# Idle fp16 matmuls in every step of an LSTM decoder

## The diff under test

In every decoder step TensorE runs three more matmuls after the recurrent ones, and three between the seed and the recurrent ones (two in a step that has a feed-forward matmul), each of 384 columns in fp16, with the identity as weights and a part of the decoder's weights as moving data; six run ahead of the first step. They write columns 128 to 511 of the bank p_small, which nothing reads. The centred tokens of the feed-forward part move from p_small to the bank p_x1.

```diff
--- before.py
+++ after.py
@@ -729,7 +729,7 @@
                     mm(p_t[0:D, 0:CC], A("Wo"), hist[:, :]).then_inc(S["f_mm"], 1)
                 elif u == 2:
                     pe.wait_ge(S["h2"], k + 1)
-                    mm(p_small[:, 0:CC], Bc("center"), h2[:, :]).then_inc(S["fcen"], 1)
+                    mm(p_x1[:, 0:CC], Bc("center"), h2[:, :]).then_inc(S["fcen"], 1)
                 elif u == 3:
                     pe.wait_ge(S["fsq"], k + 1)
                     mm(p_a[:, 0:1], sq[:, :], Bc("mean")[:, 0:1]).then_inc(S["fvar"], 1)
@@ -753,14 +753,23 @@
                     pe.wait_ge(S["at"], k + 1)
                     pe.transpose(p_x1[:, CC:2 * CC], parts[:, :], A("ident")).then_inc(S["ab_mm"], 1)
 
+            MLP_SLOTS = (1, 2, 3, 6, 7, 8, 9, 11, 12, 13)
+
+            def busy(n):
+
+                for _ in range(n):
+                    mm(p_small[:, 128:512], ident16[:, :], Ua[:, 1024:1408])
+
             def dec_body(k, behind, extra={}):
                 for u in range(CH_T):
                     seed(lambda part: zcs[part][:, :], k * CH_T + (T + u))
                     if behind:
                         mlp(u, k - 1)
+                    busy(2 if behind and u in MLP_SLOTS else 3)
                     if u in extra:
                         extra[u]()
                     recur(0, 2, k * CH_T + (T + u), 0)
+                    busy(3)
 
 
             rivals = wrow[0:1, :].rearrange("p (h t b) -> p h t b", h=2, b=B)
@@ -772,6 +781,7 @@
                                         A("ident", 1)[:, 0:1])
                 last.then_inc(S["wc_mm"], 1)
 
+            busy(6)
             dec_body(0, False)
             with pe.Fori(1, CHUNKS - 1) as k:
                 dec_body(k, True)
@@ -926,8 +936,8 @@
 
                 if u == 1:
                     act.wait_ge(S["fcen"], k + 1)
-                    act.activation(sq[:, :], p_small[0:D, 0:CC], ACT.Square).then_inc(S["fsq"], 1)
-                    act.copy(cen[:, :], p_small[0:D, 0:CC]).then_inc(S["cenc"], 1)
+                    act.activation(sq[:, :], p_x1[0:D, 0:CC], ACT.Square).then_inc(S["fsq"], 1)
+                    act.copy(cen[:, :], p_x1[0:D, 0:CC]).then_inc(S["cenc"], 1)
                 elif u == 7:
                     act.wait_ge(S["u_mm"], 2 * k + 2)
                     act.activation(usq[:, :], p_b[:, 0:256], ACT.Square).then_inc(S["usq"], 1)
```

## The program it belongs to

```python
def step(carry, xw):
    h, c = carry
    z = xw + h @ U                      # U: 128 x 512, batch of 8
    i, f, g, o = jnp.split(z, 4, axis=-1)
    i, f, g, o = sigmoid(i), sigmoid(f), tanh(g), sigmoid(o)
    c = f * c + i * g
    h = o * jnp.tanh(c)
    return (h, c), h
...
rep = jnp.broadcast_to(latent[:, None, :], (8, 192, 256))
dec = _lstm(rep @ Wd + bd, Ud, return_sequences=True)
h = h + dec @ Wo + bo
...
x = layernorm(h)
y = gelu(x @ w1 + b1) @ w2 + b2         # times x @ wr + br, for the chosen tokens
```

## The kernel as it stood

| | us |
|---|---|
| median of three runs (lowest, highest) | 740.0 (739.51, 741.07) |
| the profiled execution | 737.75 |
| its span in the profile | 735.9 |
| TensorE busy, matmuls | 548.2 (74%) |
| VectorE busy | 500.2 (68%) |
| ScalarE busy | 314.9 (43%) |
| mean granted TensorE clock | 0.545 |

### One profiled run, no edit

The page is one execution under the profiler, slowest core; times in us unless marked ns, Lnnn a source line. Parts: engine busy times, 40 slices in busy tenths (PEclk is TensorE's granted clock), DMA queues, the critical chain, the costliest instruction groups (busy, mean ns, idle before and its releaser), DMA issues.

```text
span 735.9 us, 29166 instructions
## 1 busy us (share of the span) xinstructions
PE 548.2 (74%) x10334; PEld 458.6 (62%) x10334; DVE 500.2 (68%) x3749; ACT 314.9 (43%) x1954; POOL 79.0 (11%) x251
## 2 busy tenths in 40 slices
PE   6996768888888888888886566776776777677763
PEld 5765657777777777777775455555565555555542
DVE  5774777777777777777776556565665666566564
ACT  3675445555555555555554233333333333333320
POOL 7755000000000000000000010011011011101101
PEclk9997555555555555555555555555555555555555
DMA  8990000000000000000000000000000000000000
GB/s 326 399 367 1 2 3 3 2 0 0 0 0 0 0 0 0 0 0 0 0 2 2 1 2 1 0 0 0 0 0 0 0 0 0 0 0 0 1 1 22
DMA packets 5455, 20.92 MB, mean 28 GB/s; under 512 B 2593, under 2 KB 2595, under 8 KB 3238
## 3 DMA queue, kind: packets, MB, share of 16 engines
q1 hardware_dynamic: 3846, 19.64, 6.9%
q0 software_dynamic: 768, 0.53, 0.2%
q10 hardware_dynamic: 800, 0.20, 0.1%
HBM read 19.98 MB, written 0.39 MB: 28 GB/s over the span
## 4 chain that ended last, share of the span: by engine, by line
issue 85%; PE 6%; POOL 5%; DVE 2%; DMA 1%; POOLq 1%; ACT 1%; SPq 0%; DVEq 0%
POOL rt L452 2%; PE p_b L464 1%; PE p_a L464 1%; PE zA L464 1%; POOL ru L452 1%; PE p_x L464 1%; POOL rstd L452 1%; DMA X<-xg 1%; PE zB L464 1%; DVE qsum L964 1%; POOLq L451 1%; PE p_x L512 0%; DVE beats L1273 0%; PE p_small L464 0%; ACT qk L801 0%
## 5 line engine op out<-in xcount | busy, mean ns | idle before, releaser
L912 ACT ACTIVATE p_x<-G 128x8 f32<-128x8 f32 x576 | 103.8, 180 | 218.8 <-DVE G L1150 218.8
L464 PE MATMUL zA<-ha,Ua 128*128 128x8 f16 x1152 | 113.3, 174 | 75.6 <-DVE ha L1163 72.1
L1163 DVE TENSOR_TENSOR ha<-osc,p_x 128x8 f16<-128x8 f32 x576 | 93.2, 162 | 94.3 <-ACT p_x L912 94.2
L1144 DVE SCALAR_TENSOR_TENSOR prod<-G 128x16 f32<-128x16 f32 x576 | 101.2, 176 | 79.8 <-ACT G L906 77.2
L464 PEld LDWEIGHTS zA<-ha,Ua 128*128 128x128 f16 x1152 | 81.0, 104 | 114.9 <-DVE ha L1163 108.0
L906 ACT ACTIVATE G<-zA 128x24 f32<-128x24 f32 x384 | 73.2, 191 | 128.2 <-PE zA L464 126.8
L464 PE MATMUL zA<-ha,Ul 128*128 128x8 f16 x1152 | 105.7, 168 | 0.0
L1150 DVE SCALAR_TENSOR_TENSOR G<-prod 128x8 f32<-128x8 f32 x576 | 95.8, 166 | 6.6
L1156 DVE TENSOR_SCALAR osc<-G 128x8 f32<-128x8 f32 x576 | 94.1, 163 | 0.0
L464 PE MATMUL zA<-hb,Ua 128*128 128x8 f16 x1152 | 92.8, 174 | 0.5 <-DVE hb L1169 0.2
L464 PEld LDWEIGHTS zA<-ha,Ul 128*128 128x128 f16 x1152 | 85.4, 108 | 0.0
(11 more groups left out here) (255 smaller groups left out, 1544.3 us busy)
## 6 DMA issues: line engine op xcount, KB each, us to landing
X<-xg SPq DMA_DIRECT2D x8, 1024.0 KB, 12.4
XT<-xt SPq DMA_DIRECT2D x8, 1024.0 KB, 14.4
ca<-packa SPq DMA_DIRECT2D x1, 1024.0 KB, 17.3
ca<-packa SPq DMA_DIRECT2D x1, 978.5 KB, 16.2
ca<-packa SPq DMA_DIRECT2D x1, 264.5 KB, 2.8
emb<-table,hidx POOLq DMA_INDIRECT x16
out<-fin SPq DMA_DIRECT2D x2, 96.0 KB, 1.9
out<-fin ACTq DMA_DIRECT2D x2, 96.0 KB, 1.9
```

The costliest lines, as they stand in the source:

```text
L464: return pe.matmul(o, l, r, start=start, stop=stop, skip_group_check=True)
L912: act.activation(tc[d], G[d][:, 1 - par, 0, :], ACT.Tanh, scale=0.5).then_inc(L["tanhc"][d], 1)
L1144: v.scalar_tensor_tensor(prod[d][:, :, :], G[d][:, par, 2:4, :], 1.0, G[d][:, par, 0:2, :], ALU.add, ALU.mult).then_inc(L["prod"][d], 1)
L1163: v.tensor_tensor(ha[d][:, :], osc[d][:, :], tc[d], ALU.mult).then_inc(L["ha"][d], 1)
```

## Measured

Change in run time: +0.27%.

The kernel took 742.17 us (median of 20 runs, 740.28 to 743.69) against 739.99 us before (20 runs, 739.06 to 742.39): a ratio of 1.0027 with a 95% interval of 1.0018 to 1.0035. It became slower by 2.2 us. The profiled execution took 740.85 us, its span 739.0.

A forecast was written before the change was run, and what follows sets the result against it. It took a chain of dependent small instructions, not TensorE's throughput, as the bound. From about 740 us, 8 to 11 us off the steps and 2 us charged to the feed-forward part gave 732 us, 8 times in 10 between 718 and 750.

The forecast's parts named there:

- the clock rises and stays: Decoder steps: TensorE's granted clock goes from 0.50 to 1.00 within the first steps and stays there.
- 8 to 11 us come off the steps: From hb to the gates, 40 to 60 ns saved a step at the higher clock, over 192 steps.
- 2 us are lost to the feed-forward part: Feed-forward part: fp32 matmuls, 491 ns a pass, shrink, but two added matmuls take that room again; 2 us charged.
- the idle matmuls fit: In each step: six added matmuls, 0.96 us, fit barely into two idle stretches with room for about 1.1 us.
- 40 to 60 ns off each step: The 0.24 us from hb to the gates shortens by this estimate, covering three weight loads, their matmuls and the last one's latency.
- its way to the slower side: In 110 feed-forward steps added matmuls delay the next step by 0.15 us: about 751 us; slower overall had chance 0.31.

## Afterwards

### Why the prediction was wrong

It forecast 732 us, faster, from three terms: the clock rises and stays, 8 to 11 us come off the steps, and 2 us are lost to the feed-forward part. The kernel took 742.17 us against 739.99. The time lay within the stated range and on the other side of 740. The gain on which the forecast rested was about 1.2 us instead of 8 to 11, and nine of the added matmuls, ahead of the first step, cost 2.9 us that the sum did not have.

**What was right: the idle matmuls fit, and the clock rises.** From 400 to 715 us the granted clock is 0.99, its upper level of 2.4 GHz, where it was 0.50 before, and a plain step with six idle matmuls takes 1.61 us as one without them does. The prediction put an idle matmul at 160 ns; at the full clock they start 162 ns apart.

**The step that failed first: 40 to 60 ns off each step.** The prediction took that from the stretch between hb, the low fp16 part of h, and the gates, saying itself that most of a matmul's 174 ns does not seem to scale with the clock. In the trace that stretch is 0.32 us where it was 0.33. An 8-column matmul went from 174 to 170 ns, and the recurrent ones follow each other at 25 ns (0.15 us for six gaps) where it was 27 (0.16 us). The Trainium skill, "TensorE: Matmul & The Clock Gate", section "Wait — 56ns, not 53.3ns?", says that matmuls do not start less than about 25 ns apart, however few columns they have; the trace agrees with its 25 ns at the full clock, and the 27 at half leave 2 ns a matmul to win. With idle matmuls in half of the steps only, a step at the full clock with nothing in its way took 1.607 us, and one at half clock 1.620: 13 ns. Over 192 steps that is at most 2.5 us. Between the two profiles the plain steps gained 1.17 us in all, 7 ns each, not 8 to 11 us. This is no more than plain steps at half clock differ between runs (1.614 us in the kernel before, 1.620 with the nine matmuls ahead of the first step alone). The rest of a step is ScalarE's and VectorE's, and their instructions took as long as before: the gates' tanh 191 ns in both profiles, ha 162 and 163.

**The term that was missing: the start, and it is the main cause of the loss.** The sum charged the idle matmuls only in the steps, at the full clock. Nine of them run before the first gates, at half clock, when TensorE has nothing to hide them behind: the constant input has just arrived and the first step waits for its seed. From that input to the first gates the changed kernel takes 3.54 us, against 0.65. With these nine alone the kernel took 743.02 us against 740.09, +2.9; with the change but without them 740.26, no different from before, although its first two steps, still at half clock, took 2.35 us each. With all idle matmuls in place but 8 columns wide it took 741.08, and the start 0.90 us: so it is the columns at the lower clock that cost, and hardly the instructions.

**The second missing term: the end.** Behind the last step the feed-forward part's matmuls are on the path, and the clock is still up for the first three, here before and after:

```profile
713.34 0.69 PE L464 MATMUL p_t<-hist,ca 128*64 128x128 f32 x2 [1.34 <-DVE hb L1169]
...
714.46 0.79 PE L464 MATMUL p_small<-h,cb 64*128 64x128 f32 x2 [0.44 <-DVE h L1215]
...
715.62 0.58 PE L464 MATMUL p_a<-cb,sq 64*128 64x1 f32 x2 [0.36 <-ACT sq L929]
...
717.24 0.43 PE L464 MATMUL p_t<-hist,ca 128*64 128x128 f32 x2 [0.84 <-DVE hb L1179]
...
718.11 0.49 PE L464 MATMUL p_x<-h,cb 64*128 64x128 f32 x2 [0.43 <-DVE h L1225]
...
718.96 0.38 PE L464 MATMUL p_a<-cb,sq 64*128 64x1 f32 x2 [0.36 <-ACT sq L939]
```

That gives 0.76 of the 0.80 us by which the end became shorter. The change without the nine matmuls, which ends at the full clock too, has the same 23.1 us behind its last gates. Three runs that end at half clock have the 23.9 of the kernel before: with the nine matmuls alone, with idle matmuls in half of the steps, and with 8 columns.

**The feed-forward part: about the right size, by luck.** The prediction charged 2 us because the added matmuls take again the room that the fp32 ones give back, and its way to the slower side had 110 steps lose 0.15 us each because the added ones run into the arrival of ha, the high fp16 part of h. In the trace only two of the ten steps of a chunk with a feed-forward matmul lose: the period behind step 0 went from 1.61 to 1.66 us and that behind step 1 from 1.68 to 1.715, 0.93 us in all over 11 chunks. One step of the last chunk, where eight small transposes come on top of the idle matmuls, went from 1.71 to 2.23. In the other eight the period is as before, to 0.01 us. The two are those whose fp32 matmul fills half of the array and 128 columns. Here is the first of them in the timeline of the changed kernel, and behind it a later one with a full-width matmul:

```profile
561.65 0.19 PE L464 MATMUL zB<-zcs,ident 128*128 128x8 f16 x2
...
561.77 0.43 PE L464 MATMUL p_t<-hist,ca 128*64 128x128 f32 x2
...
562.11 0.16 DVE L1173 TENSOR_TENSOR ha<-osc,p_x 128x8 f16<-128x8 f32 x1 [0.16 <-ACT p_x L922]
562.13 0.50 PE L464 MATMUL p_small<-Ua,ident 128*128 128x384 f16 x2
...
562.47 0.17 PE L464 MATMUL zA<-ha,Ua 128*128 128x8 f16 x1
...
569.88 0.19 PE L464 MATMUL zB<-zcs,ident 128*128 128x8 f16 x2
...
569.93 0.47 PE L464 MATMUL p_a<-ca,rstd 128*128 128x128 f32 x2
...
570.24 0.49 PE L464 MATMUL p_small<-Ua,ident 128*128 128x384 f16 x2
```

In the first, ha is there at 562.27 and its matmul starts only at 562.47, behind the two idle ones: what the way to the slower side described, in two steps of a chunk and not in ten. The half-width matmul starts 0.12 us after the seed ahead of it and the next idle one 0.36 us after that; with the full-width one it is 0.05 and 0.31. The Trainium skill, "TensorEngine Tiling (Array Packing)", section "Key Properties", says that changing the tiling mode drains TensorE; the trace agrees in so far as both starts come later. No run here took these waits away alone, so that they are the reason is not shown.

So the sum is: start +2.9, steps +0.3 (1.17 gained, 0.93 and 0.53 lost), end -0.8. That makes +2.4 us; the medians show +2.2.

### What to carry to other kernels

Before paying for a higher TensorE clock, split the time of the matmuls on the path into what grows with the columns and what does not; here the full clock took 4 ns off the 174 of an 8-column matmul. Idle work that is free once the clock is up takes twice as long while it is not (a matmul of 384 columns held TensorE for 0.32 us at 0.50 and for 0.16 at 1.00), so charge the stretch until it rises at the lower clock, and look for what waits behind it; here nine matmuls there cost more than 192 steps gave. The first six stand behind TensorE's wait for the constant input, in which it was idle for 0.80 us; no run put them ahead of it. A resource that looks busy for 70% of a stage need not be the limit: here the path only passed through the latency of its matmuls.

### What the runs showed of the hardware

The clock came back down quickly: with idle matmuls in half of the steps it was still 1.00 in the first step without them (TensorE busy for 1.13 of 1.61 us) and 0.59 on average over the next (0.83 of 1.62). So stopping half-way made each later chunk pay for a new start, about 2.7 us for its first step. And a step whose matmuls on the path have 8 columns each runs almost equally fast at 1.2 and 2.4 GHz: 1.620 and 1.607 us, under one per cent.
